# A two-layer mixture pipeline on one core: 32 expert turns in a row, attention in each, early statistics in the fill

## The chip, the cores and the metric

One Trainium2 chip, one core. The number that counts is the device time of one execution, in microseconds (us). Three runs of the kernel before took 824.87, 825.01 and 826.67 us; the median is 825.01. TensorE is called PE, VectorE DVE, ScalarE ACT, GpSimd POOL and SyncE SP, as in the rows of the profile.

## The reference

The input x is (32, 64, 16, 16) in f32. Four layers follow one another:

```python
# L0: gate from max and mean over channels' rows, 5x5 convolution; out = x0 * sigmoid(y)
# L1: three 7x7 gates (over C-W, H-C, H-W) of max and mean, mixed by a softmax over pooled logits
# L2 attention: h = layernorm(x); e = tanh(h Wp^T + bp) . Wg; gate = sigmoid-like of e
#               x += (sum over the last 16 tokens of gate * h) / (sum of gates)
# L2 ffn:       h = layernorm(x); top-2 of 8 experts by h Wg + bg, softmax of the two
#               x += sum over experts w_e * (gelu(h W1_e + b1_e) W2_e + b2_e)
# L3 attention: h = layernorm(x); s = tanh(h fc_w^T + fc_b) . score_w
#               x += running softmax(s) average of h along the sequence (each step needs the one before)
# L3 ffn:       as the L2 ffn, with its own weights
```

The kernel takes the tokens in 16 blocks of 512 tokens with 64 features. L2 attention, L2 ffn, L3 attention and L3 ffn of a block need one another in that order; L3 attention of a block also needs that of the block before (running maximum, sum and numerator). The 32 ffn passes, two for each block, are by far the largest work on PE.

## The kernel before

A front part computes L0 and L1 for all 16 maps (about the first 108 us). The last step of L1 is done in eight groups of two maps: DVE combines the branches (`last_maps` on DVE, five instructions), PE transposes the group into token order (`last_maps` on PE, line 829) and ACT copies it to the SBUF tile `T` (line 596). Group g holds blocks 2g and 2g+1.

Then comes a software pipeline of iterations, each called by a slot name and a number: A-2, B-2, A-1, B-1, A0, B0 and so on to A18. Every engine runs the same sequence of iterations, each with its own in-order list of instructions, and semaphores tie them together. One iteration can hold five jobs, each for another block:

- the main job: one ffn pass (here called a turn). PE makes first products (`mm1`, lines 840 and 841), ACT applies gelu (line 610), PE spreads the routing weights over rows (`spread`, line 873) and makes second products (`mm2`, line 882), DVE adds the bias and multiplies by the weights (`multiply`, line 1219), POOL adds the four pairs of experts (line 474). The last pair is left for the next iteration (`fin`), where PE turns the sum back (`end_sum`, line 901) and DVE adds it to the tokens (`end`, lines 1295 and 1297). For L3, PE turns the result once more (`end_turn`, line 910), ACT copies it (line 633) and SP sends it out (line 411);
- one attention (`att`): DVE applies the norm (line 1268), PE transposes (line 926), ACT and DVE split the tokens into high and low halves (lines 641 and 1279), PE projects (line 936), DVE and ACT form the score; for L2 the gates (`gates`, `gated`, line 1399), for L3 the running maximum and exponentials;
- the tail of the attention of the iteration before: for L2 window sums on PE (`windows`, lines 947 to 949) and their mean on DVE (lines 1408 to 1416), for L3 running sums, numerators and result on DVE (lines 1458 to 1478);
- the preparation (`prep`) of the next turn: norm on ACT (line 648), split, routing logits on PE (line 959) and the choice of the two experts on DVE (lines 1304 to 1341);
- the statistics of the tokens that the next iteration's attention and preparation need (`norm_stats`, `norm_variance`, lines 1238 to 1259, on DVE), and POOL's power -0.5 of them (`power`, line 482).

Slot A runs L2 turns with L3 attention, slot B runs L3 turns with L2 attention. A block's L3 turn can come only five iterations after its L2 turn. So A0, A1 and A2 carry L2 turns, the first L3 turn is in B2, and B0 and B1 have no turn at all; at the end A16 and A17 have none. There are 41 iterations for 32 turns. `slot_a` and `slot_b` (lines 312 to 316) number the turns 0 to 31. The middle (k from 4 to 13) is a hardware loop; the rest is written out.

`MAPS_AT` gives the iterations in which DVE computes a group of maps, inside the iteration between the low halves and `project_sum`. `TURN_AT` gives those ahead of which PE transposes a group and ACT copies it; the transposes go to the PSUM banks of the first products (`ps[:, g % 2]`), so the first turns wait for the copies (`mm1`: `conv_s ... T_`). Attention and routing have PSUM banks of their own, `mps["l"]` and `mps["f"]`.

On DVE the order inside an iteration is written out by hand at the end of its `slots`: norm apply, window tail or sums, multiply 0, low half of the attention, numerators and causal result, low half of the preparation, maps, project sum, multiply 1, first choice, score, maxima, second choice, multiply 2, end, gates, statistics, rest of the gates or exponentials, multiply 3.

Of the kernel before, what the change touches and what calls it, by code (L numbers as in the profile page):

```python
# [19 lines left out]

# [12 lines left out]
P = 128  # L33
# [3 lines left out]
D = C  # L37
# [36 lines left out]
L2_V, L2_WX = 2 + 4 + 8 + 1 + 3, 2 + 4 + 8 + 1  # L74
L3_V, L3_ARG = 2 + 4 + 6 + 5 + 5 + 4 + 2, 2 + 4 + 6
L3_SUMS = L3_ARG + 5 + 5
# [17 lines left out]
def build(nc, x, consts, sel_img, sel_pair, scal, taps, hw_rows, ws, w2a, w2b, b1, b2, out):  # L94
    with ExitStack() as ctx:
# [78 lines left out]
        chains = {"A": ("l3", "f1"), "B": ("l2", "f0")}  # L174
        every = ("l2", "f0", "l3", "f1")
        nst = {s: sb(f"nst_{s}", [P, 2 * NT, 6]) for s in chains}
        nsm = {s: sb(f"nsm_{s}", [P, 2 * NT, 8]) for s in chains}
        nmb = {s: sb(f"nmb_{s}", [P, NT]) for s in chains}
        nrs = {s: sb(f"nrs_{s}", [P, 2 * NT]) for s in chains}
# [4 lines left out]
        tn.update({c: in_bands(NT, D) for c in ("f0", "l3", "f1")})  # L184
# [47 lines left out]
        norm_v = {s: sem(f"norm_{s}_vector") for s in chains}  # L232
        bias_done = {c: sem(f"{c}_bias") for c in ("f0", "f1")}
        tokens_normed = {c: sem(f"{c}_normed") for c in ("f0", "f1")}
# [3 lines left out]
        cp = {c: sem(f"{c}_weights") for c in ("f0", "f1")}  # L238
# [79 lines left out]
        def steps(slots):  # L318

            def valid(k):  # L320
                return 0 <= k < BP

            def on(b, full):
                return b if full or valid(b) else None

            def slot_of(slot, k, full=False):
                if slot == "A":
                    slots("A", k, slot_a(k) if full or valid(k) else None, on(k - 3, full), on(k - 1, full), on(k - 2, full),  # L330
                          k, on(k + 1, full), on(k + 2, full), on(k + 1, full))
                else:
                    slots("B", k, slot_b(k) if full or valid(k - 2) else None, on(k, full), on(k + 2, full), on(k + 1, full),
                          k - 2, on(k - 1, full), on(k, full), on(k - 1, full))
            return slot_of

        def pipeline(eng, slots, last_maps=None, before=()):

            slot_of = steps(slots)
            for slot, k in (("A", -2), ("B", -2), ("A", -1), ("B", -1), ("A", 0)):  # L340
                for group, at in enumerate(before):
                    if at == (slot, k):
                        last_maps(group)
                if (slot, k) != ("A", 0):
                    slot_of(slot, k)
            for k in range(4):
                for slot in "AB":
                    for group, at in enumerate(before):
                        if at == (slot, k) and at != ("A", 0):
                            last_maps(group)  # L350
                    slot_of(slot, k)
            with eng.Fori(4, BP - 2) as k:
                slot_of("A", k, full=True)
                slot_of("B", k, full=True)
            for k in range(BP - 2, BP + 3):
                slot_of("A", k)
                if k < BP + 2:
                    slot_of("B", k)


        MAPS_AT = (("A", -2), ("B", -2), ("B", -1), ("A", 0), ("B", 0), ("A", 1), ("B", 1), ("A", 2))
        TURN_AT = (("A", -2), ("A", -1), ("A", 0), ("B", 0), ("A", 1), ("B", 1), ("A", 2), ("B", 2))

        def norms(slot, k):

            return k - 1 if slot == "A" else k + 2


        def after(slot, k):
            return ("B", k) if slot == "A" else ("A", k + 1)  # L370


        def own_slot(f, b):
            return slot_a(b) if f == 0 else slot_b(b + 2)
# [9 lines left out]
        def _(sp):  # L384
# [22 lines left out]
            def slots(slot, k, main, fin, att, prep, blk, tail, next_att, next_prep):  # L407
                if slot == "A" and fin is not None:

                    sp.wait_ge(fin_s[1], fin * 2 + 2)  # L410
                    sp.dma_start(out[:, bass.ds(fin * HW, HW)], ob[:]).then_inc(out_done, 16)
# [6 lines left out]
        def _(pool):  # L418
# [45 lines left out]
            def slots(slot, k, main, fin, att, prep, blk, tail, next_att, next_prep):  # L464
                layer, mixture = ("l3", "f1") if slot == "A" else ("l2", "f0")
                f = 0 if slot == "A" else 1
# [9 lines left out]
                def power():  # L476

                    s, k2 = after(slot, k)
                    for b, c, q in ((next_att, chains[s][0], slice(0, NT)), (next_prep, chains[s][1], slice(NT, 2 * NT))):
                        if b is not None:  # L480
                            pool.wait_ge(norm_v[s], norms(s, k2) * NORM_V + NORM_PRE)
                            pool.tensor_tensor(nrs[s][:, q], nsm[s][:, q, 5], mhalf[:, q], ALU.pow).then_inc(rstd_done[c], 1)  # L482
# [8 lines left out]
                def choices():  # L491

                    if prep is None:
                        return
# [1122 lines left out]
```

## Time and profile before

| | |
|---|---|
| median of 3 runs | 825.01 us |
| profiled execution: its time | 826.31 us |
| profiled execution: span from first to last instruction | 824.5 us |
| mean granted clock of PE in the span | 0.92 |
| PE busy | 715.6 us (87%) |
| DVE busy | 595.2 us (72%) |
| ACT busy | 530.6 us (64%) |
| POOL busy | 276.7 us (34%) |
| HBM read and written | 8.50 and 2.10 MB |

In the profile's rows a share is that of the span. A time in front of a timeline row is the start in us from the span's start, then the duration; "x4" merges instructions that follow one another, and the bracket at the end is the idle time of that engine before the row and what ended it. L882 is line 882. A granted clock of 1.00 is PE at 2.4 GHz, 0.50 at 1.2 GHz.

### The profile page before, as it was taken

The page shows a single profiled execution, that of the slowest core. Times are in us where ns is not written, and L with a number is a line of the kernel's source. Part 1 is how long each engine was busy: PE and PEld are TensorE (multiplying, and loading weights), DVE is VectorE, ACT ScalarE, POOL GpSimd, SP SyncE. Part 2 cuts the span into 40 slices and gives each one's busy share as a digit, 9 for nine tenths or more (in the row PEclk, how much of TensorE's full clock was granted, in tenths as well). Part 3 has the DMA queues.
Part 4 walks back from the last instruction along what each step waited for, and adds up shares of the span by engine and source line. Part 5 has one row for each costly group of instructions (what it writes and reads, how often), then busy time and mean ns, then how long its engine had stood idle before and what let it go on. Part 6 is the DMA issues. An engine that isn't in the chain of part 4 may idle for free.

```text
span 824.5 us, 14128 instructions
## 1 busy us (share of the span) xinstructions
PE 715.6 (87%) x3266; PEld 430.6 (52%) x3266; DVE 595.2 (72%) x2212; ACT 530.6 (64%) x1107; POOL 276.7 (34%) x420
## 2 busy tenths in 40 slices
PE   4487722967789999999999999999999999999776
PEld 3486612543445555555555555555555555554443
DVE  6489566479777878787878777877878787764541
ACT  0031102745578878887888888888888778877554
POOL 4544001222133334343443343434333333433131
PEclk9768955878799999999999999999999999999788
DMA  8900000000000000000000000000000000000000
GB/s 194 219 0 1 1 0 0 0 2 0 1 1 0 8 1 8 1 6 0 6 6 0 6 0 6 0 6 0 6 0 6 0 6 1 7 1 8 6 7 7
DMA packets 10240, 10.97 MB, mean 13 GB/s; under 512 B 6304, under 2 KB 8992, under 8 KB 10016
## 3 DMA queue, kind: packets, MB, share of 16 engines
q1 hardware_dynamic: 9840, 9.63, 5.0%
q10 hardware_dynamic: 368, 0.97, 0.4%
q8 instruction: 13, 0.21, 0.1%
q14 instruction: 19, 0.16, 0.1%
HBM read 8.50 MB, written 2.10 MB: 13 GB/s over the span
## 4 chain that ended last, share of the span: by engine, by line
PE 50%; DVE 25%; issue 10%; ACT 9%; POOL 3%; DMA 1%; DVEq 1%; ACTq 0%; POOLq 0%
PE ps L882 17%; PE ps L840 10%; PE ps L841 8%; ACT bands L648 4%; POOL nrs_B L482 3%; DVE ts_l L1279 2%; PE ps L746 2%; PE ps L936 2%; PE ps L873 2%; ACT wsf L610 2%; DVE nst_B L1238 1%; ACT ts_l L641 1%; DVE xn L1087 1%; PE ps L959 1%; PE ps L782 1%
## 5 line engine op out<-in xcount | busy, mean ns | idle before, releaser
L610 ACT ACTIVATE wsf<-ps,b1s 128x512 f32<-128x512 f32 x512 | 331.1, 690 | 102.0 <-PE ps L841 100.1
L882 PE MATMUL ps<-wsf,w 128*64 128x512 f32 x1024 | 248.0, 605 | 3.6 <-DVE bands L1219 3.3
L840 PE MATMUL ps<-ts_f,wsx 128*128 128x512 f32 x512 | 220.7, 431 | 8.4 <-ACT T L596 7.8
L841 PE MATMUL ps<-ts_f,wsx 128*128 128x512 f32 x512 | 206.7, 404 | 0.0
L840 PEld LDWEIGHTS ps<-ts_f,wsx 128*128 128x128 f32 x512 | 99.6, 195 | 110.9 <-ACT wsf L610 49.7
L1219 DVE SCALAR_TENSOR_TENSOR bands<-ps,b2s,bands 128x512 f32<-128x512 f32 x128 | 95.9, 749 | 79.1 <-PE ps L882 77.0
L474 POOL TENSOR_TENSOR gxn<-gxn,bands 128x512 f32<-128x512 f32 x64 | 81.8, 1279 | 115.5 <-DVE T L1478 62.9
L882 PEld LDWEIGHTS ps<-wsf,w 128*64 128x64 f32 x1024 | 62.8, 136 | 103.3 <-issue 86.9
L841 PEld LDWEIGHTS ps<-ts_f,wsx 128*128 128x128 f32 x512 | 99.8, 195 | 17.9
L497 POOL TENSOR_TENSOR bands<-bands 128x32 f32<-128x32 f32 x32 | 8.2, 255 | 224.4 <-DVE rs L1341 224.4
L618 ACT ACTIVATE bands<-ps 128x512 f32<-128x512 f32 x128 | 76.4, 597 | 3.7 <-PE ps L873 3.0
L474 POOL TENSOR_TENSOR gxn<-bands 128x512 f32<-128x512 f32 x32 | 41.2, 1288 | 69.3 <-DVE bands L1219 69.3
L873 PE MATMUL ps<-rT,selpr 128*128 128x512 f32 x128 | 55.7, 435 | 0.0
L1279 DVE TENSOR_TENSOR ts_l<-ps,ts_l 64x256 fp32r<-64x256 f32 x64 | 27.0, 422 | 39.6 <-ACT ts_l L641 38.5
L482 POOL TENSOR_TENSOR nrs_B<-nsm_B,mhalf 128x4 f32<-128x4 f32 x32 | 32.0, 1011 | 65.7 <-DVE nsm_B L1259 65.6
L721 PE MATMUL ps<-X,cst 128*128 128x128 f32 x128 | 24.8, 383 | 18.9 <-DVE X L1065 10.8
L482 POOL TENSOR_TENSOR nrs_A<-nsm_A,mhalf 128x4 f32<-128x4 f32 x32 | 32.7, 1034 | 22.4 <-DVE nsm_A L1259 22.4
L926 PE MATMUL ps<-cst,bands 128*128 128x128 f32 x128 | 24.2, 290 | 15.4 <-DVE bands L1268 9.8
L721 PEld LDWEIGHTS ps<-X,cst 128*128 128x128 f32 x128 | 24.2, 295 | 19.3 <-DVE X L1065 11.2
L1279 DVE TENSOR_TENSOR ts_f<-ps,ts_f 64x256 fp32r<-64x256 f32 x64 | 27.0, 422 | 8.8 <-ACT ts_f L641 7.2
L901 PE MATMUL ps<-cst,gxn 128*128 128x128 f32 x128 | 21.1, 291 | 10.4 <-DVE bands L1324 8.2
L926 PEld LDWEIGHTS ps<-cst,bands 128*128 128x128 f32 x128 | 15.4, 144 | 27.5 <-DVE bands L1268 10.5
(221 smaller groups left out, 1027.2 us busy)
## 6 DMA issues: line engine op xcount, KB each, us to landing
wsf<-ws SPq DMA_DIRECT2D x2, 1092.0 KB, 13.5
X<-x SPq DMA_DIRECT2D x4, 512.0 KB, 7.5
out<-gxn SPq DMA_DIRECT2D x16, 128.0 KB, 1.7
bands<-taps SPq DMA_DIRECT2D x2, 496.0 KB, 9.5
mix<-sel_img ACTq DMA_DIRECT2D x1, 512.0 KB, 5.0
w<-w2a SPq DMA_DIRECT2D x1, 512.0 KB, 16.2
w<-w2b SPq DMA_DIRECT2D x1, 512.0 KB, 15.8
mhw<-hw_rows SPq DMA_DIRECT2D x16, 32.0 KB, 13.8
```

The costliest lines, as they stand in the source:

```text
L474: pool.tensor_tensor(yT[:], prod[:, 0, :] if p == 1 else yT[:], prod[:, p % 2, :], ALU.add).then_inc(added, 1)
L482: pool.tensor_tensor(nrs[s][:, q], nsm[s][:, q, 5], mhalf[:, q], ALU.pow).then_inc(rstd_done[c], 1)
L610: act.activation(hid[:, e // 2 % 2, e % 2, c, :], hps[e % 2][:, c, :], ACT.Gelu, bias=b1s[:, f, 2 * e + c:2 * e + c + 1]).then_inc(gelu_do ...
L618: act.activation(wb[:, p % 2, :], wps, ACT.Copy).then_inc(wb_ready, 1)
L721: m = pe.matmul(ps[:, bank, half * HB * W:(half + 1) * HB * W], avg, X[:, b, h * W:(h + 1) * W], start=(h == 0), stop=(h == H - 1))
L840: pe.matmul(dst, weights[0], tokens[0], start=True, stop=False)
L841: return pe.matmul(dst, weights[1], tokens[1], start=False, stop=True)
L873: pe.matmul(wps, selpr[:, p * P:(p + 1) * P], rT[ff][:], start=True, stop=True).then_inc(spread_done, 1)
L882: m = pe.matmul(yps[h * D:(h + 1) * D, :], w2[ff][:, 2 * p + h, c, :], hid[:, p % 2, h, c, :], start=(c == 0), stop=(c == NC2 - 1))
L926: m = pe.transpose(mps[bank][:, i * P:(i + 1) * P], two, ident)
L1219: dve.scalar_tensor_tensor(prod[:, q % 2, :], yps, b2s[:, ff, q:q + 1], wb[:, q % 2, :], ALU.add, ALU.mult).then_inc(scaled, 1)
L1279: s.did(dve.tensor_tensor(pair_of(ts[c][others, :], i), pair_of(mps[bank][rows, 0:BT // 2]), pair_of(ts[c][rows, :], i), ALU.subtract))
```

## The change

The iterations are numbered n = 2k for A and 2k + 1 for B, from -4 to 32, which makes 37 in place of 41. Every n from 0 to 31 has a turn: 0 to 4 are L2 turns of blocks 0 to 4, 28 to 31 L3 turns of blocks 12 to 15, and between them even n are L2 and odd n L3 turns. Every n from -3 to 28 has an attention: L2 of blocks 0 to 4 at -3 to 1, then L2 at odd n up to 23 and L3 at even n up to 24, L3 of blocks 12 to 15 at 25 to 28. An attention's tail comes at the next n, a preparation one n ahead of its turn. Turns, preparations and buffers are counted by n, no longer by layer; the attentions' results count on semaphores of their own (`tailed`).

In the iterations before 0, DVE computes the statistics for the next iteration right behind the window tail and not behind the whole attention, and POOL takes its power first. The transposes of the maps go to `mps["l"]`, wait there for the project sum of the attention before, and the first products no longer wait for the copies. `MAPS_AT` and `TURN_AT` are the same, so maps groups 3 to 7 lie in n = 0 to 4, which all have a turn now. The loop covers k from 4 to 11.

```diff
-        def slot_a(k):
-            return k if isinstance(k, int) and k < 2 else k * 2 - 2
-        def slot_b(k):
-            return k * 2 - 1 if not isinstance(k, int) or k < BP else k + BP - 2
...
+        def work(n):
+            if not 0 <= n < 2 * BP:
+                return None
+            if n < 5:
+                return 0, n
+            if n >= 2 * BP - 4:
+                return 1, n - BP
+            return (0, n // 2 + 2) if n % 2 == 0 else (1, n // 2 - 2)
+        def attended(n):
+            if -3 <= n < 2 or n > 1 and n % 2 and n <= 2 * BP - 9:
+                return "l2", n + 3 if n < 2 else (n + 7) // 2
+            if n >= 2 and n % 2 == 0 and n <= 2 * BP - 8:
+                return "l3", n // 2 - 1
+            if 2 * BP - 8 < n <= 2 * BP - 4:
+                return "l3", n - 13
+            return None
...
+                return Slot(slot, k, n, f, work(n), work(n - 1), work(n - 2), attended(n), work(n + 1), attended(n - 1),
+                            attended(n + 1), work(n + 2))
...
+            with eng.Fori(4, BP - 4) as k:
+                slots(slot_of("A", k))
+                slots(slot_of("B", k))
...
+        TURNED = {0: 0, 2: 1, 4: 2, 6: 3, 7: 7}
...
 POOL, slots
+                early = isinstance(t.k, int) and t.k < 0
+                if early:
+                    power()
...
-                power()
+                if not early:
+                    power()
...
 ACT, last_maps
-                own.did(act.activation(T[:, g * 512:(g + 1) * 512], ps[:, g % 2, :], ACT.Copy))
+                own.did(act.activation(T[:, g * 512:(g + 1) * 512], mps["l"], ACT.Copy))
...
 PE, last_maps
-                if g >= 3:
-                    pe.wait_ge(gelu_done, (g - 1) // 2 * 16)
                 pe.wait_ge(conv_v, CONV_V[f"x2_{2 * g + 1}"])
-                if g >= 2:
-                    pe.wait_ge(conv_s, CONV_S[f"T_{g - 2}"])
+                if t.tail is not None:
+                    layer, b = t.tail
+                    pe.wait_ge(cv[layer], b * ATT_V[layer] + 4)
...
 PE, mm1
-                        if isinstance(main, int) and main < 4:
-                            pe.wait_ge(conv_s, CONV_S[f"T_{(2, 4, 6, 7)[main]}"])
...
 PE, turn and windows
+                        if isinstance(t.k, int) and (t.slot, t.k) in TURN_AT:
+                            pe.wait_ge(conv_s, CONV_S[f"T_{TURN_AT.index((t.slot, t.k))}"])
...
 DVE, norm_tokens
+                    if t.next_att is not None:
+                        which, b = t.next_att
+                        if which == "l3":
+                            dve.wait_ge(fin_v[0], b * 2 + 2)
+                        elif isinstance(b, int) and b in TURNED:
+                            dve.wait_ge(conv_s, CONV_S[f"T_{TURNED[b]}"])
+                    if t.next_prep is not None:
+                        which = ("l2", "l3")[t.next_prep[0]]
+                        dve.wait_ge(tailed[which], (t.next_prep[1] + 1) * TAIL_V[which])
...
 DVE, norm_apply and sums
+                    if ended_layer == layer:
+                        dve.wait_ge(cv[layer], att * ATT_V[layer])
...
+                    dve.wait_ge(cv["l3"], (tail + 1) * ATT_V["l3"])
...
 DVE, order of an iteration
                 norm_apply()
+                window_mean()
+                sums()
+                window_add()
+                if early:
+                    norm_tokens()
+                    norm_stats()
+                    norm_variance()
                 multiply(0)
...
-                norm_stats()
-                norm_variance()
+                if not early:
+                    norm_stats()
+                    norm_variance()
```

## Rows read from the trace of the kernel before

**Rows 1.** The page: busy time, share, instructions; then the chain that ended last, by engine.

```profile
PE 715.6 (87%) x3266; PEld 430.6 (52%) x3266; DVE 595.2 (72%) x2212; ACT 530.6 (64%) x1107; POOL 276.7 (34%) x420
...
PE 50%; DVE 25%; issue 10%; ACT 9%; POOL 3%; DMA 1%; DVEq 1%; ACTq 0%; POOLq 0%
```

**Rows 2.** Busy time by stretch: from:to, us, PE, PEld, DVE, ACT, POOL, clock, DMA, GB/s.

```profile
144.46:176.30 31.84, 24.83 (x100) 15.03 (x100) 19.56 (x65) 18.60 (x36) 7.41 (x12) 0.82 0.00 1
176.30:211.27 34.97, 25.60 (x106) 15.73 (x106) 29.53 (x112) 18.50 (x39) 8.75 (x14) 0.79 0.00 1
211.27:235.39 24.12, 19.75 (x84) 11.66 (x84) 19.21 (x85) 16.31 (x33) 6.51 (x15) 0.92 0.00 1
274.31:741.12 466.81, 462.22 (x2150) 261.55 (x2150) 363.36 (x1480) 377.90 (x800) 179.33 (x287) 1.00 0.01 4
430.24:449.51 19.27, 18.96 (x88) 10.50 (x88) 15.64 (x67) 15.87 (x34) 7.63 (x13) 1.00 0.02 7
449.51:469.26 19.75, 19.66 (x96) 11.44 (x95) 15.09 (x61) 15.73 (x33) 7.43 (x12) 1.00 0.00 0
741.12:770.45 29.33, 23.19 (x103) 12.41 (x103) 18.02 (x70) 17.04 (x35) 9.40 (x12) 0.90 0.02 6
770.45:797.01 26.56, 21.27 (x85) 11.67 (x83) 12.49 (x46) 15.39 (x30) 6.72 (x12) 0.89 0.02 6
797.01:824.50 27.49, 21.21 (x78) 11.32 (x76) 3.85 (x6) 13.50 (x24) 4.36 (x6) 0.81 0.03 10
```

**Rows 3.** The same view, a stretch at half clock from B1 into turn 2.

```profile
201.55:215.20 13.65, 6.89 (x21) 5.12 (x21) 12.53 (x53) 3.38 (x7) 4.01 (x9) 0.50 0.01 2
```

**Rows 4.** Timeline of the fill: start, duration, engine, line, operation, idle before.

```profile
115.72 0.98 DVE L1268 TENSOR_SCALAR bands<-T,nsm_B,nrs_B 128x64 f32<-128x64 f32 x4 [1.06 <-POOL nrs_B L482]
...
121.89 0.29 DVE L1353 TENSOR_TENSOR bands<-ps,sc 128x128 f32<-128x128 f32 x1
...
125.25 0.43 DVE L1399 TENSOR_TENSOR bands<-bands 128x256 f32<-128x256 f32 x1
...
128.12 0.42 DVE L1416 TENSOR_TENSOR T<-T,bands 128x256 f32<-128x256 f32 x1
...
130.52 0.17 DVE L1259 TENSOR_SCALAR nsm_B<-nsm_B 128x8 f32<-128x8 f32 x1
...
136.59 0.69 DVE L1172 TENSOR_TENSOR mix<-gcw,ghc 128x512 f32<-128x512 f32 x1
...
139.68 0.29 DVE L1353 TENSOR_TENSOR bands<-ps,sc 128x128 f32<-128x128 f32 x1
...
144.46 0.79 PE L840 MATMUL ps<-ts_f,wsx 128*128 128x512 f32 x1 [3.64 <-ACT T L596]
...
144.94 0.43 DVE L1399 TENSOR_TENSOR bands<-bands 128x256 f32<-128x256 f32 x1
```

**Rows 5.** Timeline of PE in turn 2, which holds a group of maps.

```profile
227.06 1.94 PE L882 MATMUL ps<-wsf,w 128*64 128x512 f32 x8 [0.87 <-DVE bands L1219]
...
232.18 1.94 PE L882 MATMUL ps<-wsf,w 128*64 128x512 f32 x8 [0.90 <-DVE bands L1219]
...
234.04 0.66 PE L829 MATMUL ps<-cst,X 128*128 128x128 f32 x4
```

**Rows 6.** Timeline of an odd turn in the middle.

```profile
439.82 0.87 DVE L1279 TENSOR_TENSOR ts_f<-ps,ts_f 64x256 fp32r<-64x256 f32 x2
...
442.23 0.19 DVE L1324 TENSOR_TENSOR bands<-ps,bands 128x32 f32<-128x32 f32 x1
...
442.96 0.60 PE L901 MATMUL ps<-cst,gxn 128*128 128x128 f32 x4
```

**Rows 7.** Timeline of the end, after the last turn.

```profile
814.08 0.51 PE L873 MATMUL ps<-rT,selpr 128*128 128x512 f32 x1
...
821.97 0.39 ACT L633 ACTIVATE gxn<-ps 128x256 f32<-128x256 f32 x1 [6.75 <-PE ps L910]
```

More of the change, by code:

```diff
@@ L21 @@
+from collections import namedtuple
 from contextlib import ExitStack
@@ L337, in pipeline @@
[L337 to L358, printed above, removed]
+        def work(n):
[6 more added lines that the diff above has]
+            return (0, n // 2 + 2) if n % 2 == 0 else (1, n // 2 - 2)
@@ new lines, in pipeline, with straight @@
+        def pipeline(eng, slots, last_maps=None, turns=()):
+            def straight(slot, k):
+                if (slot, k) in turns:
+                    last_maps(turns.index((slot, k)), slot_of(slot, k))
+                slots(slot_of(slot, k))
+            for k in range(-2, 4):
+                straight("A", k)
+                straight("B", k)
+            with eng.Fori(4, BP - 4) as k:
+                slots(slot_of("A", k))
+                slots(slot_of("B", k))
+            for k in range(BP - 4, BP + 1):
+                straight("A", k)
+                if k < BP:
+                    straight("B", k)
@@ L652, in att_project, with stack @@
-                def att_project():
-                    if att is None:
-                        return
-                    act.wait_ge(cv[layer], att * (L3_V if layer == "l3" else L2_V) + 4)
-                    act.activation(pj[layer][:], pj[layer][:], ACT.Tanh).then_inc(ca[layer], 1)
-                def att_exponent():
-                    if att is None:
-                        return
+                def stack(c, b, n_t, bank):
+                    act.wait_ge(ct[c], b * n_t + 1)
+                    for r, rows in enumerate((slice(0, D), slice(D, P))):
+                        act.activation(pair_of(ts[c][rows, :], r), pair_of(mps[bank][rows, 0:BT // 2]), ACT.Copy).then_inc(ca[c], 1)
@@ L677, in turned @@
                         return
-                    own_f = "f0" if f == 0 else "f1"
-                    act.wait_ge(ct[own_f], blk * 3 + 3)
-                    for i, rows in enumerate((slice(0, D), slice(D, P))):
-                        act.activation(pair_of(rT[f][rows, :], i), pair_of(mps["f"][rows, 0:BT // 2]), ACT.Copy).then_inc(ca[own_f], 1)
+                    act.wait_ge(ct[own_chain], t.k * 3 + 3)
+                    for r, rows in enumerate((slice(0, D), slice(D, P))):
+                        act.activation(pair_of(rT[t.f][rows, :], r), pair_of(mps["f"][rows, 0:BT // 2]), ACT.Copy).then_inc(ca[own_chain], 1)
                 for p in range(NP):
                     gelu(2 * p, 0)
-                    if p == 1:
-                        stack(layer, att, 3 if slot == "B" else 2, "l")
+                    if p == 1 and t.att is not None:
+                        stack(t.att[0], t.att[1], 3 if t.att[0] == "l2" else 2, "l")
                     gelu(2 * p, 1)
                     if p == 1:
-                        stack(mixture, prep, 3, "f")
+                        if t.prep is not None:
+                            stack(chain, i, 3, "f")
                     elif p == 2:
@@ L984, in slots @@
                     if p == 1:
-                        turn(layer, att, "l")
-                        turn(mixture, prep, "f")
+                        if t.att is not None:
+                            turn(t.att[0], "l")
+                        if t.prep is not None:
+                            turn(chain, "f")
                     elif p == 2:
@@ L1503, in slots @@
                 score()
-                if slot == "A":
-                    maxima()
+                maxima()
                 route_second()
                 route_diff()
-                if slot == "A":
+                ends_first = t.next_att is not None and t.next_att[0] == "l3"
+                if not ends_first and not early:
                     norm_tokens()
```

531 lines of the change are left out of this document (258 added, 273 removed).

## The prediction

> **What bounds the kernel now.** I read the page's busy shares first, then its chain of waits, then a table of busy time and granted clock by stretch, and last the timeline of the stretches that the change touches. TensorE (PE) is busy for 87% of the span and is the largest part of the chain that ends last [rows 1]. The table shows why the other 13% matters. Every turn of the expert layer (one block through the 8 experts, 32 turns, called 0 to 31 in order) starts with line 840's first product. In the middle PE is simply full: an odd turn takes 19.27 us with PE busy 18.96, an even one 19.75 with 19.66, both at clock 1.00, and the 24 turns 5 to 28 take 466.81 us with PE busy 462.22 [rows 2]. There VectorE (DVE), at 15 to 16 us of a turn, has slack, and nothing but less PE work helps. The edges differ: turns 0 and 1 last 31.84 and 34.97 us, 29 and 30 last 29.33 and 26.56, at a mean clock of 0.79 to 0.90 [rows 2]. These four contain the four iterations without expert work (B0, B1, A16, A17), where attention and routing of later blocks run by themselves, latency bound. Against 19.5 us for a turn (half of 19.27 + 19.75) they hold 12.3 + 15.5 + 9.8 + 7.1 = 44.7 us. Turn 2, at 24.12, holds 4.6 more: it begins while the clock is still at half (1.2 GHz; the half-rate stretch 201.55 to 215.20 began in the bubble before it [rows 3]) and carries a group of the last maps.
>
> **The change, term by term.** The time line is that of the profiled execution: span 824.5, its time 826.31, so 1.8 us lie outside the span; the median of the runs, 825.01, is 1.3 below that execution.
>
> *The fill, up to the first product.* Before, the first product starts at 144.46, 3.64 us after PE was ready, because it must wait for a T copy on ScalarE [rows 4]: the maps were turned through its own banks. After, the turning goes to the spare bank and that wait is gone, but attention for blocks 1 and 2 is put into iterations -2 and -1, ahead of turn 0, on the in-order DVE. I walk it from rows 4:
> - Iteration -3: early statistics of block 1 cost 1.65 us (four bn_stats and the variance), 1.2 of which fills DVE's wait for ScalarE's stack. Gated end of block 0: 125.68 + 0.45 = 126.15.
> - Iteration -2: gated end to window add end is 2.86 before (125.68 to 128.54), with the next norm apply now inside it: 129.0. Statistics and variance 2.15 (128.54 to 130.69): 131.2. Now block 1's attention, which lay in the next iteration before: low half 0.9, projection on PE 1.1, then project sum to gated 3.79 (121.89 to 125.68): 137.0.
> - Iteration -1: window 2.86 and statistics 2.15 again: 142.0; two low halves 0.9 each: 143.8; maps group 2 takes 3.09 (136.59 to 139.68): 146.9; project sum 0.6: 147.5. PE's transposes of group 2 now wait for that project sum, as they share its bank, and the first product is queued behind them: 1.1 us at half clock, 148.6.
>
> So the first product comes 4.1 us later. Without any cost for the added attention it would be 3 us earlier than before (139.68 + 0.6 + 1.1); with the whole 10 us of one attention alone in the fill (115.7 to 125.68) added to 144.46 it would be 154.5. The walk lies between and I take it. The early power on GpSimd has nothing queued behind it in these iterations; without the early statistics each of the two iterations would put its 2.1 us of statistics and 1 to 2 us of power behind the attention.
>
> *Turns 0 to 4.* The bubbles B0 and B1 go. What is late next: five map groups (3 to 7), which had two bubbles to lie in, now all sit in full turns. Each adds 3.09 us to DVE between its low halves and its project sum. Turn 2 of before shows such a case: PE stood 0.87 and 0.90 us before its second and third group of second products, waiting for DVE's multiply, and the transposes took 0.66 [rows 5], of which I count 0.46 since the next product starts before their modelled end. That is 2.2 us. In turn 3 the causal results lie in front of the maps too. From a middle odd turn [rows 6]: the last low half ends at 440.69, the route add ends at 442.42 and PE's end sum uses it at 442.96, half a microsecond later. Shifted by 3.09 it ends 445.51, so PE loses 2.55, plus 0.46 for the transposes: 3.0. Bounds for a group are 0.46 (all hidden) and 3.55 (none hidden).
> Turn 0: 19.75, less 2.6 because it finishes no predecessor (a group of second products takes 1.9, the rest is an estimate), plus 2.0 for the first 4 us at half clock, plus about 1.2 for its maps: 20.4. Gated of iteration -1 then ends at 146.9 + 5.69 (139.68 to 145.37) = 152.6, about when PE is through its first eight products, so it costs next to nothing. Turns 1, 2 and 4: 19.75 + 2.2 = 21.95 each (turn 1 has window sums though it is odd). Turn 3: 19.27 + 3.0 = 22.3. Sum 108.55; turn 5 starts at 257.15, not 274.31.
>
> *Turns 5 to 28.* Same pairs of work, same instruction order: 466.8. In turns 25 to 28 the second-layer attention follows itself, so DVE has both its scores and its causal results, about 1.1 us more than an even turn's 15.1; PE loses some 0.35 a turn as variance ends later against the product that waits for it: +1.5. Nothing hidden costs more than 1.1 x 4. Sum 468.3.
>
> *Turns 29 to 31 and the end.* The bubbles A16 and A17 go. A turn without attention is an odd turn less its turning and projection, 0.8 us: 18.7, 18.3 without window sums and 18.0 without the next preparation (estimates; the nearest rows are 17.07 for turn 31 up to 814.08, which stood at half clock for 5 us, and 19.75). After the last turn comes the same end as before: 814.08 to 824.5, 10.4 us, the last ScalarE copy at 821.97 [rows 7]. Sum 65.4.
>
> Waits added elsewhere (DVE on its own earlier results in norm apply and sums; PE's turn and window sums on a T copy that heads ScalarE's queue) are met when reached; without that, PE's whole turn is queued behind them. The loop's 10 trips become 8 with the same body. The 16 output transfers keep their order; the last one ends the kernel as before.
>
> Total: 148.6 + 108.55 + 468.3 + 65.4 = 790.85 of span; + 1.8 = 792.7 against 826.31; against the median, 1.3 less, 791.4.
>
> **A rule that speaks against it.** Turn 2's two stalls of 0.9 us left the clock at 1.00: its mean of 0.92 over 24.12 us is all explained by the 3.93 us up to 215.20 at half [rows 2, 3]. The Trainium skill (TensorE: Matmul & The Clock Gate, "A second HAM failure mode: psum-queue depth-cycling") says that short PE idles between groups of matmuls can make the clock swing between its two levels. Turns 0 to 4 will have such idles in every turn; by the row they cost only themselves, 10.6 us over five turns, and by the rule PE would run a part of these turns at half clock besides, which is rival 4.
>
> **Rivals.**
> 1. DVE's backlog adds up: each group costs its full 3.55 us (17.8, not 10.6) and the fill takes its upper bound (+5.9): 804.5. For it: variance has no slack against the next turn. Against: DVE's idle in a turn is 3.6 us (19.27 less 15.64). Range 797 to 807; 0.15.
> 2. Better: the maps hide down to 0.46 each (-8.3) and the fill costs nothing (-4.1): 779. For it: DVE's idle just named. Against: rows 5. Range 779 to 786; 0.13.
> 3. It does not do what it says: some seam (the first layer's block 0 to turn 5, or 25 to 28) still waits, and only the end's 16.9 us is gained: 808. Against: every block has at least the three iterations between its attention and its turn that it had. 0.04.
> 4. Slower: PE's clock stays at half through turns 0 to 4 because DVE interrupts it in each. Their 108 us would last some 97 us longer (five turns of PE work at half rate): 889. It is slower than before from 67 us at half clock on, since half of that is the 33.6 us gained. Against: turn 2. 0.05 that it costs over 15 us, 0.02 that it is slower.
>
> **How the numbers follow.** The forecast, 786 to 797, has 0.63. Rivals 1 and 2 lie beside it and half of each is taken in: 783 to 804. A difference below 0.2% (1.7 us) is no change here; only rival 4 comes near it: faster 0.97, same 0.01, slower 0.02.
>
> **What would show it.** Right: first product at 147 to 151; turns 0 to 4 of 20 to 23 us, with PE waiting on line 1219's successor for about 1 us twice a turn; one half-clock stretch in the fill and none later until the last 10 us; turns 5 to 28 within 2 us of 466.8. Wrong: a first product past 154, a half-clock stretch in turns 0 to 6, or an idle PE over 3 us anywhere between turn 0 and turn 31.

## The result and the profile after

The changed kernel takes 794.82 us (median of four runs, 792.08 to 796.26) against 825.69 for the kernel before in the same session (824.87 to 826.67): a ratio of 0.9622, 95% interval 0.9593 to 0.9651, or 31 us less. The forecast was 791.4 (783 to 804). The profiled execution took 792.08 with a span of 790.3, where the prediction's sum stood at 792.7 and 790.85.

The page of the changed kernel, answering to [rows 1]: busy time, share and instructions of each engine; the granted clock in 40 slices; the chain that ended last.

```profile
PE 703.3 (89%) x3266; PEld 423.1 (54%) x3266; DVE 597.4 (76%) x2212; ACT 528.1 (67%) x1107; POOL 277.4 (35%) x420
...
PEclk9868955599999999999999999999999999999998
...
PE 52%; DVE 23%; ACT 10%; issue 10%; POOL 2%; DMA 1%; ACTq 0%; DVEq 0%; POOLq 0%
```

The instruction counts are the same to the last one; PE's busy time falls by 12.3 us although it does the same work, because more of that work runs at full clock. The clock row stands at half in slices 6 to 8, the fill, and at full in all behind them but the last. The stretches, answering to [rows 2]: the half-clock stretch of the fill, turns 0 to 4, turns 5 to 28, 29, 30, 31 to the end (from:to, us, PE, PEld, DVE, ACT, POOL, clock, DMA, GB/s).

```profile
98.70:156.72 58.02, 24.41 (x84) 18.92 (x84) 43.66 (x187) 13.14 (x32) 8.22 (x14) 0.50 0.00 0
148.33:171.71 23.38, 21.22 (x86) 12.99 (x84) 17.65 (x71) 17.64 (x36) 4.21 (x13) 0.82 0.00 1
171.71:192.77 21.06, 20.02 (x99) 11.54 (x98) 17.60 (x66) 16.33 (x34) 7.54 (x12) 1.00 0.00 1
192.77:214.18 21.41, 20.11 (x100) 11.64 (x98) 17.67 (x66) 16.32 (x34) 7.54 (x12) 1.00 0.01 2
214.18:236.69 22.51, 19.58 (x94) 10.82 (x92) 19.22 (x72) 16.19 (x34) 7.52 (x13) 1.00 0.00 1
236.69:258.12 21.43, 20.11 (x99) 11.64 (x98) 17.68 (x66) 16.32 (x34) 7.51 (x12) 1.00 0.00 1
258.12:725.35 467.23, 462.72 (x2152) 261.99 (x2150) 376.41 (x1530) 379.20 (x804) 180.71 (x289) 1.00 0.01 4
725.35:743.93 18.58, 18.32 (x84) 9.86 (x84) 12.27 (x51) 14.82 (x30) 7.41 (x13) 1.00 0.03 9
743.93:762.53 18.60, 18.33 (x85) 9.88 (x84) 7.15 (x23) 14.82 (x30) 5.61 (x11) 1.00 0.02 8
762.53:790.30 27.77, 21.64 (x93) 11.08 (x92) 6.01 (x10) 14.02 (x26) 6.42 (x5) 0.90 0.04 14
```

Set beside [rows 2], the 34.2 us of span come out so: turns 0, 1, 29 and 30 take 81.6 us together instead of 122.7 (41.1 less), turn 2 takes 2.7 less. Turns 3 and 4 take 5.0 more, the first product comes 3.9 later, turns 5 to 28 take 0.4 more, and the end 0.3. So all but 3.6 of the bubbles' 44.7 us went; some 10 us were given back, in the fill and in the turns that took over the maps.

### The profile page after: what moved, and what is told of

Same layout as the page of the kernel before. It is cut to its first block, busy times and chain, and to the rows that moved or that the text cites. A ratio compares the mean times of both kernels' runs of the same rounds, so it can differ in the third digit from the quotient of the medians.

```text
span 790.3 us, 13649 instructions
## 1 busy us (share of the span) xinstructions
PE 703.3 (89%) x3266; PEld 423.1 (54%) x3266; DVE 597.4 (76%) x2212; ACT 528.1 (67%) x1107; POOL 277.4 (35%) x420
## 4 chain that ended last, share of the span: by engine, by line
PE 52%; DVE 23%; ACT 10%; issue 10%; POOL 2%; DMA 1%; ACTq 0%; DVEq 0%; POOLq 0%
PE ps L888 19%; PE ps L850 10%; PE ps L851 8%; ACT bands L659 4%; ACT wsf L621 2%; DVE ts_l L1289 2%; PE ps L757 2%; PE ps L879 2%; PE ps L944 2%; PE ps L908 2%; ACT rT L693 1%; ACT ts_l L651 1%; DVE xn L1094 1%; DVE nst_B L1247 1%; PE ps L969 1%
## 5 line engine op out<-in xcount | busy, mean ns | idle before, releaser
L850 PE MATMUL ps<-ts_pa,wsx 128*128 128x512 f32 x256 | 108.7, 425 | 0.0
L850 PE MATMUL ps<-ts_pb,wsx 128*128 128x512 f32 x256 | 106.9, 417 | 0.0
L851 PE MATMUL ps<-ts_pa,wsx 128*128 128x512 f32 x256 | 102.2, 399 | 0.0
L851 PE MATMUL ps<-ts_pb,wsx 128*128 128x512 f32 x256 | 101.0, 394 | 0.0
L850 PEld LDWEIGHTS ps<-ts_pa,wsx 128*128 128x128 f32 x256 | 49.0, 191 | 55.1 <-ACT wsf L621 30.8
L850 PEld LDWEIGHTS ps<-ts_pb,wsx 128*128 128x128 f32 x256 | 48.1, 188 | 46.0 <-issue 25.2
L851 PEld LDWEIGHTS ps<-ts_pa,wsx 128*128 128x128 f32 x256 | 49.0, 192 | 8.7
L851 PEld LDWEIGHTS ps<-ts_pb,wsx 128*128 128x128 f32 x256 | 48.2, 188 | 8.7
L732 PE MATMUL ps<-X,cst 128*128 128x128 f32 x128 | 24.3, 377 | 18.8 <-DVE X L1072 10.8
L488 POOL TENSOR_TENSOR nrs_B<-nsm_B,mhalf 128x4 f32<-128x4 f32 x16 | 16.3, 1019 | 62.6 <-DVE nsm_B L1268 62.6
L651 ACT ACTIVATE ts_l<-ps 64x256 fp32r<-64x256 f32 x64 | 23.9, 374 | 13.8 <-PE ps L933 13.0
```

What stands on the lines that cost most here:

```text
L651: act.activation(pair_of(ts[c][rows, :], r), pair_of(mps[bank][rows, 0:BT // 2]), ACT.Copy).then_inc(ca[c], 1)
L732: m = pe.matmul(ps[:, bank, half * HB * W:(half + 1) * HB * W], avg, X[:, b, h * W:(h + 1) * W], start=(h == 0), stop=(h == H - 1))
L850: pe.matmul(dst, weights[0], tokens[0], start=True, stop=False)
L851: return pe.matmul(dst, weights[1], tokens[1], start=False, stop=True)
```

## The experiments

Each time is the median of five executions (six for the kernel before with its clock kept up), taken in the same session as the kernel before, whose median was 825.1 to 825.6. Where two runs come from different sessions, the intervals of their ratios to the kernel before say whether a difference is clear. What a turn takes "over" is counted from a middle turn of its kind, 19.27 us for odd and 19.73 for even ones. A "product" is one matmul of PE; a range in brackets behind a time is the spread of its executions, behind a ratio its 95% interval.

### The changed kernel again

> The changed kernel again, nothing edited, as the measure for the runs beside it: 792 to 796 us, first product near 148.3, turns 0 to 4 at 23.4, 21.1, 21.4, 22.5, 21.4.

794.99 us (794.27 to 795.75), ratio 0.9632, 0.9619 to 0.9645. Its profile differs from the first one in one place. PE's timeline in turn 3 and the half-clock stretch there (windows view, columns as above):

```profile
226.62 0.40 PE L851 MATMUL ps<-ts_pb,wsx 128*128 128x512 f32 x1
229.73 1.08 PE L908 MATMUL ps<-cst,gxn 128*128 128x128 f32 x4 [2.71 <-DVE bands L1336]
...
228.50:235.40 6.90, 5.67 (x15) 2.34 (x16) 4.53 (x20) 2.16 (x5) 0.56 (x3) 0.51 0.00 0
```

The same wait of 2.7 us was in the first profile, without a fall of the clock. Here the clock falls inside it and stays at half for 6.8 us, and turn 3 takes 25.16 us instead of 22.51. That this is the usual course is inferred, as only two executions have a profile: the medians are 794.8 and 795.0 against the 792.08 of the profiled execution without the fall, and the mean granted clock of that one was 0.940, of the other eight 0.935 to 0.937.

### What the maps cost in full turns

The five steps of map groups 3 to 7 on one of 16 rows each, so 15/16 of DVE's work on them (and their values) is left out:

```diff
-                both = maps_of(branches[g])
+                h = H if g < 3 else 1
+                both = maps_of(branches[g])[:, :, 0:h, :]
...
```

> The DVE work of maps groups 3 to 7 cut to one row of sixteen (this leaves out most of the last step of L1 for 10 of the 16 maps); all instructions, waits, transposes and copies stay. Theory: the maps in full turns are what turns 1 to 4 have over 19.3 to 19.8; they fall to 19.5 to 20.3, and the kernel to 6 to 9 us less. Rival: these turns are long because first-layer turns in a row carry L2 attention and L2 tail together, whatever the maps; then less than 3 us change.

786.15 us, ratio 0.9524 (0.9511 to 0.9537): 8.8 less than the unchanged kernel. Turns 1 to 4 take 19.89, 19.93, 20.51 and 19.93; turn 0 still takes 23.49, and no clock falls in turn 3. PE's wait for the end sum in turns 0 to 4 shrinks to this row of the waits (us, times, longest), against four waits of 6.1 us in all with the maps:

```profile
PE ps L908 <- DVE bands L1337: 0.7, 1, 0.7
```

So the maps' DVE time is what turns 1 to 4 pay for: 1.2 to 1.5 us in each of turns 1, 2 and 4, and in turn 3 two or, with the clock, 4.6. It is not what makes turn 0 long. The transposes and copies of the maps stay in this run, and turns 1, 2 and 4 are only 0.2 us over an even turn: so they cost 0.2 at most.

### What the early statistics bring

The same line goes in two places, POOL's list and DVE's:

```diff
-                early = isinstance(t.k, int) and t.k < 0
+                early = False
...
```

> Early statistics undone: in the iterations before 0 statistics and power stand behind the attention again, as everywhere else. Theory of the prediction: each of iterations -2 and -1 then has 2.1 us of statistics and 1 to 2 us of power in its way, so the first product comes at 151 to 156 and the kernel takes 3 to 7 us more. Rival: DVE does the same work before gated either way, and the gated result at 152.5 and not the first product releases turn 0; then the first product stays within 1 us of 148.3 and the time within 2 us.

796.84 us, ratio 0.9651 (0.9638 to 0.9664): 1.85 slower than with them. The first product comes at 149.48, but its front part ended 0.94 later too (the first maps instruction at 108.79 against 107.85), so on its own it moved by 0.2 us. Turn 0 takes 25.52 instead of 23.37. The waits of PE in turn 0:

```profile
PE ps L957 <- DVE bands L1411: 3.1, 1, 3.1
PE ps L933 <- ACT bands L659: 1.4, 1, 1.4
```

PE stands 3.1 us before the window sums, because `gated` (L1411) of iteration -1 ends at 155.60 instead of 152.54. The early statistics are worth about 2 us, and they act through turn 0, not through the start of the first product.

### Keeping the clock up in the fill

30 products of 128x512 into an unused bank in iterations -2 and -1, with no use for the result:

```diff
+            FILL = {(-2, "turn"): 6, (-2, "project"): 8, (-1, "windows"): 1, (-1, "turn"): 5, (-1, "route"): 10}
...
+                    for _ in range(FILL.get((t.n, where), 0) if isinstance(t.k, int) else 0):
+                        pe.matmul(ps[:, 3, :], wsh[:, 0:P], wsh[:, 0:512], start=True, stop=True)
```

> 30 products of 512 columns with an unused result added to PE in iterations -2 and -1, where it is idle. Theory: turn 0 takes 23.4 us and not 20.4 because the clock stays at half until 156.7; with PE busy the clock rises before the first product, turn 0 takes 20 to 21 us and the kernel 2 to 4 us less. Rival: turn 0 is held by the gated result at 152.5 and the low halves, not by the clock; then less than 1 us is gained, or up to 1.5 lost by the added products.

794.80 us, ratio 0.9628: no gain. The clock is at full from 136.9 to 143.8 and from 147.2 on, but turn 0 takes 23.50 all the same:

```profile
152.32 0.46 PE L963 MATMUL ps<-bands,cst 128*128 128x130 f32 x2 [2.04 <-DVE bands L1421]
```

A PE at full speed reaches the window sums earlier and waits 2.04 us for `gated` instead of 0.59; then the clock falls again, from 154.0 to 160.8. Turn 1 starts at 171.70, against 171.75 without the products: the chain of latencies through `gated` bounds turn 0, and the clock alone brings nothing.

### How much of the old bubbles was clock

The kernel before, with 22 such products in each of B0, B1, A16 and A17:

```diff
...
+                        fill(4)
                     elif p == 2:
                         route()
+                        fill(12)
...
                         end_sum()
+                        fill(6)
```

> Kernel before, with 22 products of 512 columns with an unused result added to PE in each of the four iterations without a turn (B0, B1, A16, A17). Theory: 8 to 10 us of the bubbles' 44.7 are PE at half clock in the turns behind them; with PE busy the clock stays at 2.4 GHz and the kernel takes 6 to 10 us less (815 to 820). Rival: the bubbles are waits between engines, and the clock matters only inside them: less than 2 us change, or some us more by the added products.

822.23 us, ratio 0.9965 (0.9953 to 0.9977): 2.9 less. Turns 0 and 1, with those bubbles in them:

```profile
145.93:176.72 30.79, 28.04 (x122) 16.95 (x122) 19.60 (x65) 18.59 (x36) 7.42 (x12) 0.95 0.00 1
176.72:210.94 34.22, 28.94 (x128) 17.84 (x128) 29.57 (x112) 18.27 (x39) 8.76 (x14) 0.95 0.00 1
```

The clock rises from 0.82 and 0.79 [rows 2] to 0.95, yet the turns are only 1.06 and 0.75 us shorter; turns 29 and 30 are 0.14 and 1.27 shorter. So a clock near full gives back about 3 of the 44.7 us in the four turns, and the rest is read as latency. The reading has two open ends: 6.6 us of turns 0 and 1 were still at half clock, and the 22 products take some 5.5 us of PE in each bubble (an estimate from eight of them, which take 2.01 us at full clock in the last run below), part of which may stand in the way. The expectation of 6 to 10 was too high, the rival's under 2 too low.

### Can the maps lie in full turns for nothing?

First, groups 4 to 7 split in two (2 steps, then 3), one half in each of turns 1 to 8, ahead of the attention's low half; group 3 whole in turn 0:

```diff
...
+                               ((0, "low"), 3, ALL), ((1, "low"), 4, FRONT), ((2, "low"), 4, BACK), ((3, "low"), 5, FRONT),
+                               ((4, "low"), 5, BACK), ((5, "low"), 6, FRONT), ((6, "low"), 6, BACK), ((7, "low"), 7, FRONT),
+                               ((8, "low"), 7, BACK)):
...
```

> Changed kernel with maps groups 3 to 7 placed otherwise: ahead of the attention's low half, where DVE waits for ScalarE, group 3 whole in turn 0, groups 4 to 7 in two halves over turns 1 to 8 (the loop starts one pair later). Theory: a half of 1.4 to 1.6 us fits into DVE's wait of 1.0 to 1.5 us there, so turns 1 to 8 take at most 20.2 each and the kernel 5 to 8 us less. Rival: DVE's total work is the limit in these turns, so the cost only spreads over more turns: less than 2 us change.

793.05 us (790.76 to 794.97), ratio 0.9615 (0.9597 to 0.9633): 1.9 less than the unchanged kernel by the medians, but the intervals of the two ratios overlap, so no gain is shown. The halves of two steps in turns 3, 5 and 7 cost nothing (19.20, 19.19, 19.20). Those of three steps in turns 2, 6 and 8 cost 1.6 to 1.8 us (21.34, 21.55, 21.56), and in turn 4 the clock fell besides (22.99). Turn 1, odd but with the window sums of an even turn, took 20.75 with two steps, against the 19.89 that it takes with the small maps. PE's timeline in turns 4 and 6:

```profile
241.73 0.66 PE L951 MATMUL ps<-wsx,ts_l 128*128 128x128 f32 x4 [1.47 <-DVE ts_l L1307]
...
283.91 0.66 PE L951 MATMUL ps<-wsx,ts_l 128*128 128x128 f32 x4 [1.47 <-DVE ts_l L1307]
```

Then, on top, the steps of groups 1 and 2 moved into DVE's waits in iterations -4 to -1:

```diff
...
+        for key, g, steps in (((-4, "start"), 1, FRONT), ((-3, "start"), 1, (2,)), ((-3, "middle"), 1, (3, 4)), ((-2, "applied"), 2, (0,)),
+                              ((-2, "middle"), 2, (1, 2)), ((-1, "applied"), 2, (3, 4)),
...
```

> As the split of the maps, and in the fill the steps of groups 1 and 2 stand in DVE's waits of iterations -4 to -1 (for the T copy, for power, for the window sums, for the projection), none between the last low half and the project sum of iteration -1. Theory: gated of iteration -1 comes at 148 in place of 152.5, the first product at 144 to 146, and the kernel takes 3 to 5 us less than the split alone. Rival: the first turns are held by the clock, so an earlier start only brings a longer half-clock stretch: less than 1.5 us less than the split alone.

789.77 us, ratio 0.9579 (0.9566 to 0.9593). The first product comes at 144.68, 3.7 earlier; turn 0 takes 24.04, with a half-clock stretch from 151.0 to 157.8. Turn 1 starts at 168.72, against 171.15 with the split alone: it is DVE's chain in the fill that was shortened. And both with the 30 products of the clock experiment:

> As the run before it, with the 30 products of 512 columns with an unused result in iterations -2 and -1. Theory: the clock is at 2.4 GHz at the first product, 2 to 4 us less than without them, near 780 us in all. Rival: with the fill shorter the added products delay the first product as much as they give back: within 1 us of the run before it.

788.18 us, ratio 0.9563 (0.955 to 0.9576). Turn 0 takes 20.12 at full clock, but the first product comes at 147.84, since ten of the products stand in front of it (143.52 to 147.48): 3.2 lost, 3.9 won, and turn 1 starts at 167.96. Last, with every half in an odd turn (4 in turns 3 and 5, 5 in 7 and 9, 6 in 11 and 13, 7 in 15 and 17):

> The kernel with split map groups and a filled pipeline start (788.18 us), with every half group moved to an odd turn: group 4 in turns 3 and 5, group 5 in 7 and 9, group 6 in 11 and 13, group 7 in 15 and 17; group 3 stays whole in turn 0. Theory (an odd turn has room on VectorE, because its attention is the cheap one; an even turn has none): turns 2, 4, 6 and 8, which took 1.9 to 2.1 us over 19.2 there, fall to 19.4 to 19.9, turn 1, which took 1.5 over, falls to 19.5, and the odd turns stay at 19.2 even with the longer half of three operations: 8 to 9 us less, 779 to 781. Rival (the room is in the first two operations only, or the delay lies in the turn after the one that holds the half, because VectorE carries it over): the turns after the longer halves (6, 10, 14, 18) or these turns themselves take 1.5 us more, four times: 784 to 786, and the extra time is seen in turns 5, 9, 13 and 17 or just behind them.

781.81 us (780.83 to 784.34), ratio 0.9475 (0.9456 to 0.9494), the fastest here: 13.2 us under the changed kernel, 6.4 of them, by the medians, through this last step. Turns 3 to 6 of this kernel:

```profile
209.72:228.92 19.20, 18.98 (x88) 10.51 (x86) 17.20 (x67) 15.49 (x33) 7.55 (x13) 1.00 0.00 1
228.92:248.46 19.54, 19.46 (x95) 11.25 (x93) 15.12 (x61) 15.72 (x33) 7.47 (x12) 1.00 0.00 1
248.46:267.86 19.40, 18.99 (x89) 10.51 (x87) 17.43 (x70) 15.48 (x33) 7.58 (x13) 1.00 0.01 2
267.86:288.02 20.16, 20.08 (x100) 11.87 (x99) 15.66 (x66) 15.81 (x34) 7.73 (x13) 1.00 0.00 0
```

Against the split kernel with both fills, whose turns 4 to 6 are:

```profile
229.24:250.57 21.33, 19.86 (x98) 11.65 (x97) 17.84 (x68) 15.73 (x33) 7.97 (x12) 1.00 0.00 1
250.57:269.78 19.21, 18.97 (x90) 10.50 (x88) 16.83 (x67) 15.98 (x34) 7.45 (x12) 1.00 0.01 2
269.78:291.33 21.55, 20.07 (x100) 11.87 (x99) 18.05 (x69) 15.82 (x34) 8.12 (x13) 1.00 0.00 1
```

An odd turn with 17.43 us of DVE work costs 0.13 over; an even one with 17.84 costs 1.6. So DVE's sum does not decide by itself; what stands behind the added work does: in even turns PE's projection (L951 in the split kernel, L958 with both fills) waits for the low half that was pushed back. A carry is seen as the rival said, but small: the turn after each longer half takes 20.16, 0.43 over. The first product came 1.5 us later than in the kernel it builds on (149.34), with the clock at half there from 139.5 to 149.8; the two give PE and DVE the same work up to turn 1, and why the clock differed is left open.

With 4 instead of 10 products behind the routing of iteration -1:

> The kernel with all halves in odd turns, with 4 products instead of 10 behind the routing products of iteration -1: these held the first product back by 3.2 us (147.84 against 144.68 without any). Theory (the clock stays at full when less is put there, and the first product comes earlier): first product at 145.3 to 146.3, turn 0 at 20.1, 1.5 to 2.5 us less than with 10. Rival (the clock needs them): the first product comes at 145 to 146 but turn 0 takes 22 to 24 with a stretch at half clock, and the time is the same as with 10 or up to 2 us more.

782.38 us, ratio 0.9475 (0.946 to 0.949), the same. The first product comes at 146.96, turn 0 takes 22.23 with half clock up to 148.4 and from 155.2 to 158.6. This is near the rival's course, where what is gained ahead of the turn is lost in it, though the first product comes later than it said: against the split kernel with both fills (first product 147.84, turn 0 20.12) 0.9 is gained and 2.1 lost.

### Does the idle time in turn 3 lower the clock?

Eight products of 128x512 ahead of turn 3's end sum, so that PE works in that wait:

```diff
                     elif p == 2:
+                        if isinstance(t.k, int) and t.n == 3:
+                            pe.wait_ge(wb_ready, t.n * NP + 2)
+                            for _ in range(8):
+                                pe.matmul(wps, wsh[:, 0:P], wsh[:, 0:512], start=True, stop=True)
                         end_sum()
```

> The changed kernel with eight products of 128x512 into a free bank placed in turn 3 ahead of TensorE's wait for the end sum, so that this wait of 2.7 us holds 1.9 us of work; nothing of the result depends on them. Theory (the clock falls in turn 3 because TensorE stood idle there, and costs 2.6 us in the executions where it falls): no stretch at half clock in turn 3, turn 3 at 22.4 to 22.7, and the median 2 to 2.6 us below the 794.99 of the unchanged one: 792.4 to 793. Rival (the clock falls for another reason, or the longer turn 3 is not the clock's): turn 3 is still 24 to 25.5 with a stretch at half clock, and the time stays within 0.6 of 795.

796.17 us, ratio 0.9644 (0.963 to 0.9657), 1.2 slower by the medians (the intervals of the ratios overlap), turn 3 at 27.04: neither theory. The products themselves waited 2.46 us for ACT's copy of the routing weights, which is held up by the same late DVE:

```profile
229.91 3.78 PE L1007 MATMUL ps<-wsx 128*128 128x512 f32 x8 [2.46 <-ACT bands L629]
```

So PE was idle as before, the clock fell from 229.2 to 236.1, and the eight products came on top at half speed. The second form writes to the next first product's bank, which is free earlier:

```diff
-                            pe.wait_ge(wb_ready, t.n * NP + 2)
+                            pe.wait_ge(gelu_done, main * 16 + 10)
...
-                                pe.matmul(wps, wsh[:, 0:P], wsh[:, 0:512], start=True, stop=True)
+                                pe.matmul(hps[0][:, 0, :], wsh[:, 0:P], wsh[:, 0:512], start=True, stop=True)
```

> The kernel of the run before with its eight products in turn 3 put into the bank that the next first-layer product takes, which is free 0.7 us before the wait begins (in the run before they waited 2.46 us for ScalarE's copy of the routing weights, so TensorE stood idle all the same). Theory (the clock falls in turn 3 because TensorE stands idle there): the wait for the end sum is 0.8 to 1.0 us instead of 2.7, no stretch at half clock in turn 3, turn 3 at 22.4 to 22.7, and the median 2 to 2.6 us below the 794.99 of the unchanged one: 792.4 to 793. Rival (the clock falls for another reason, or the longer turn 3 is not the clock's): turn 3 still 24 to 25.5 with a stretch at half clock, and a time within 0.6 of 795.

792.35 us (792.08 to 793.43), ratio 0.9603 (0.959 to 0.9617): 2.64 less than the unchanged kernel, and clear of its interval. PE's timeline in turn 3:

```profile
226.99 0.40 PE L851 MATMUL ps<-ts_pb,wsx 128*128 128x512 f32 x1
227.22 2.01 PE L1007 MATMUL ps<-wsx 128*128 128x512 f32 x8
230.10 0.63 PE L908 MATMUL ps<-cst,gxn 128*128 128x128 f32 x4 [0.86 <-DVE bands L1340]
```

The end sum starts no earlier than before, but PE stood only 0.86 us, the clock stays at full, and turn 3 takes 22.50. So the long idle is shown to be what brings the fall and its cost: without it the median is 2.64 us lower, by the 2.65 that turn 3 loses in the profile with the fall. It does not bring the fall each time, as the first profile shows, and what decides that is left open.

## Why the prediction was right, and where it was not

The time was right because the large term was: 44.7 us in four bubbles, priced from the turns' lengths, of which the new order left 3.6. The kernel before with its clock kept up agrees that most of it was latency (about 3 us came back by the clock). That the span of the profiled execution lies within 0.6 us of the sum is in part luck: turn 0 took 3.0 more than forecast, turns 1, 2 and 4 together 1.9 less, and turns 5 to the end 1.5 less. Step by step:

**The fill: right to 0.3 us.** Its landmarks in the changed kernel, as rows of the timeline that answer to [rows 4]:

```profile
125.47 0.43 DVE L1411 TENSOR_TENSOR bands<-bands 128x256 f32<-128x256 f32 x1
136.46 0.43 DVE L1411 TENSOR_TENSOR bands<-bands 128x256 f32<-128x256 f32 x1
143.74 0.69 DVE L1179 TENSOR_TENSOR mix<-gcw,ghc 128x512 f32<-128x512 f32 x1
146.83 0.29 DVE L1365 TENSOR_TENSOR bands<-ps,sc 128x128 f32<-128x128 f32 x1
148.33 0.78 PE L850 MATMUL ps<-ts_pa,wsx 128*128 128x512 f32 x1
152.11 0.43 DVE L1411 TENSOR_TENSOR bands<-bands 128x256 f32<-128x256 f32 x1
```

`gated` ends at 125.90, 136.89 and 152.54 (walked: 126.15, 137.0, 152.6), the maps group at 146.83 (146.9), and the first product starts at 148.33 (148.6). One sentence of this step was wrong: that without the early statistics each iteration would put some 3 to 4 us behind the attention. Taken back, they moved the first product by 0.2 us and turn 0 by 2.15. DVE does the statistics in order in either place, so only part of them was ever to be hidden.

**Turn 0: 23.37, forecast 20.4.** The sentence that `gated` of iteration -1 "costs next to nothing" is the second miss: its time was right and its price was not. It and the norm behind it stopped PE twice, and the clock was at half until 156.72 and not for the first 4 us. PE's waits in turns 0 to 4, of which the last three lie in turn 0:

```profile
PE ps L908 <- DVE bands L1336: 6.1, 4, 2.7
PE ps L933 <- ACT bands L659: 0.8, 1, 0.8
PE ps L888 <- DVE bands L1226: 0.6, 1, 0.6
PE ps L957 <- DVE bands L1411: 0.6, 1, 0.6
```

For this profile alone the 3 us can be split, as an estimate: 2.2 for the clock (8.4 us at half cost 4.2 in place of 2.0, if PE is taken as busy throughout), 1.4 for L957 and L933, less 0.6 as the maps cost less than the 1.2 allowed. But the clock is not what turn 0 lacked. The kernel with the second form of the eight products has the same turn 0 with the clock at half for 5.4 us in place of 8.4 (up to 150.7 and from 157.5 to 160.9), and it takes 23.49 all the same, because PE waits longer at the same two places:

```profile
PE ps L933 <- ACT bands L659: 1.8, 1, 1.8
PE ps L957 <- DVE bands L1415: 1.3, 1, 1.3
```

With the small maps it takes 23.49 too, so the 1.2 us for maps cost nothing here. What was priced too low is the chain through `gated` and the norm: shortening the fill's chain brought the start of turn 1 forward by 2.4 us, the clock alone by nothing, and the clock on top of the shorter chain by another 0.8.

**Turns 1 to 4: the size near, the place wrong in three of four.** Forecast 21.95, 21.95, 22.3 and 21.95; the profiled execution has 21.07, 21.40, 22.51 and 21.44. The 2.2 us were taken from two stalls before second products [rows 5]. In the changed kernel these are gone in turns 1 to 4, and PE waits for the route add (L1336) at the end sum (L908) in each, as the prediction had it for turn 3 alone. A wait there of 1.0 to 1.2 us is most of the 1.2 to 1.5 that the maps cost in these turns, against 2.2 forecast; the 0.46 for the transposes was at most 0.2. In turn 3 the wait of 2.70 stands against the walked 2.55. By the prediction's own terms the maps of the five turns add up to 10.8 us (1.2, three times 2.2, 3.0) and not to the 10.6 that it names.

**Turn 3's clock: the step that failed in most executions.** "By the row they cost only themselves" holds for idles of 0.9 us, on which it rested, and for the 1.0 to 1.2 us of turns 1, 2 and 4. It was carried over to an idle of 2.7 us, which no row of before showed in a full turn. That idle put the clock to half, 2.65 us in turn 3, and this is most of the 3.4 us between forecast and median. It is rival 4 in one turn of five, with 2.65 of its 97 us. The Trainium skill (TensorE: Matmul & The Clock Gate, "A second HAM failure mode: psum-queue depth-cycling") says that short idles between groups of products can make the clock swing. The traces agree for turn 3, where one idle of 2.5 to 2.7 us did it in most executions, and not for the idles of 0.9 to 1.2 us in turns 1, 2 and 4. Of the prediction's own signs of a wrong step a half-clock stretch in turn 0 and, in most executions, one in turn 3 came true.

**Turns 5 to 28 and the end: right but for one term.** 467.23 against 468.3; PE is busy for 462.72, so it stays full. The 1.5 us added for turns 25 to 28 were 0.45: these turns take 77.24, against 76.79 before. From turn 29 on 64.95 against 65.4, with 18.58 and 18.60 where 18.7 and 18.3 were estimated, and the end as in [rows 7].

**The rivals.** The first (backlog adds up, 804.5) is out: each turn starts afresh, and the group's cost stayed near 1.5 us. The second (maps hide, 779) was wrong for this kernel, but the run with all halves in odd turns shows that DVE's idle time, which spoke for it, is there, in odd turns: 781.81, with the shorter fill and the 30 products in it besides. The third (a seam waits) is out: from turn 5 to turn 30 no wait of PE is longer than 0.3 us:

```profile
PE ps L944 <- DVE ts_l L1289: 1.4, 9, 0.2
PE ps L933 <- ACT bands L659: 0.5, 2, 0.3
```

## What to carry to other kernels

Price a pipeline bubble by the length of its turns against a full turn, and ask separately what of it is clock; here a clock near full gave back 3 us of 45. When work moves off a bubble into full turns, look for the consumer behind it on the in-order engine, not for that engine's mean idle time: three steps of a group cost 0.1 us in odd turns and 0.4 in the turn behind, but 1.6 to 1.8 us in even ones. A long stall should be priced with the half clock that may follow it, and filling a single wait with idle products can be worth a run: for the wait of 2.7 us in turn 3 it gave 2.64.

## What the runs showed of the hardware

- PE idle for 2.46 to 2.71 us in turn 3, which is full otherwise, met half clock in four profiled kernels: for 6.8 us in three (the changed kernel again, the first form of the eight products, and the fill's clock kept up) and 3.4 without the early statistics. The same 2.70 us left the clock at full in the first profile of the changed kernel. Idles of 0.86 to 1.20 us in turns 1 to 4 never lowered it. One of 1.47 us did in turn 4 of the split kernel (242.5 to 245.9), and the same idle in eleven other turns of the three kernels with split groups did not.
- In turn 0 shorter idles than in turn 3 went with a fall. In nine profiled kernels the clock was at full when PE's waits in that turn began, and in eight of them it fell again, for 3.4 or 6.8 us; the longest idle of the turn was 1.27 to 3.15 us in these; in the ninth, the split kernel with both fills, one of 1.86 us left it at full. So the length of an idle alone does not tell whether the clock falls.
- Products that keep the clock up must not wait themselves: eight that waited for a late copy made turn 3 1.9 us longer, eight that did not wait made it 2.7 us shorter.
